# A transformer layer on one core: moving the self attention's products ahead of the scatters of slots

### What does this kernel compute?

```python
x = x + xattn(layernorm(x), ctx_1024, mask)   # 16 heads of 16 over 257 context rows per sequence
x = x + attn(layernorm(x))                    # differential self attention, 8 heads of 2 halves, 32 keys
x = x + ffn(layernorm(x))                     # mixture of 8 experts, the best 2 of each row

# attn
scores = einsum('bqhif,bkhif->ibhqk', qs, ks_) * scale
atts = softmax(scores, axis=-1)
att = atts[0] - diff_weight * atts[1]
o = einsum('bhqk,bkhe->bqhe', att, vs)
rms = rsqrt(mean(o * o, axis=(-2, -1)) + eps)
y = ((o * rms * norm_w) @ Wo.T + bo) * (1 - diff_weight)
```

### Which lines change?

GpSimd makes the spread of a tile's last batch and then the products of the self attention at the end of the tile's own pass, ahead of the two scatters; before, the scatters came first and the products in the next pass, behind that spread and the queries of one batch. VectorE's work on the self scores is cut in two: turning and maxima stand ahead of the first mask of j = 3, the subtraction right behind its last mask and ahead of the slots and of y0. The copy of the second half of the turned probabilities at j = 0 of a closing tile goes from VectorE to ScalarE, behind its second exponential. The last tile's self scores and the code after the loop keep their order.

```diff
@@ GpSimd, body
-                if attend:
-                    spread_batch(t - 1, BT - 1)
                 if cross:
                     prepare_ahead(t, 0)
-                if close:
-                    close_att(t)
-                if cross:
                     spread_batch(t, 0)
...
                     if not is_last(t):
                         prepare_ahead(t, 3)
+                if cross and not is_last(t):
+                    spread_batch(t, BT - 1)
+                if attend and not is_last(t):
+                    close_att(t + 1)
                 if close and not is_last(t):
                     close_slots(t, slots_stored)
@@ ScalarE
+            def turn1(b):
+                act.wait_ge(pT_ps, 2 * b)
+                a.copy(pT[1][:, :, :], bank[5][:, :].rearrange("p (k n) -> p k n", k=KT)).then_inc(pT1_evac, 1)
...
+                        if g == 1 and j == 0 and close:
+                            turn1(b)
@@ VectorE
                 step(w.tensor_reduce(s1_max[:, :], s1[:, :, :], AX.X, ALU.max))
+
+            def attend_centre():
+
                 w.tensor_tensor(s1[:, :, :], s1[:, :, :],
                                 s1_max[:, :].unsqueeze(2).to_broadcast([P, H, S]), ALU.subtract
                                 ).then_inc(s1_ready, 1)
...
+                    if j == 3 and attend and not is_last(t):
+                        attend_softmax(t)
                     mask_scores(t, j, 0)
                     mask_scores(t, j, 1)
-                    if has_prev:
+                    if has_prev and not (j == 0 and close):
                         turn1(b)
...
                     mask_scores(t, j, 2)
                     mask_scores(t, j, 3)
+                    if j == 3 and attend and not is_last(t):
+                        attend_centre()
                     if j == 3 and close:
                         close_slots(t)
...
-                    if j == 3 and attend and not is_last(t):
-                        attend_softmax(t)
```

More of the change, by code:

```diff
@@ L1331, in _ @@
             turn0(B)
-            act.wait_ge(pT_ps, 2 * B)
-            a.copy(pT[1][:, :, :], bank[5][:, :].rearrange("p (k n) -> p k n", k=KT)).then_inc(pT1_evac, 1)
+            turn1(B)
             attend_exp(T - 1)
```

### Where does the old version spend its time?

How to read it: one execution, slowest core, us unless ns; L and a number is a source line. 1 busy time by engine, 2 the same in 40 slices (tenths; PEclk the granted TensorE clock), 3 DMA queues, 4 the chain that set the end, 5 groups by cost and what they waited for, 6 DMA issues and landing times. The chain is left out here.

```text
span 484.4 us, 11401 instructions
## 1 busy us (share of the span) xinstructions
PE 453.9 (94%) x3598; PEld 314.0 (65%) x3598; DVE 279.4 (58%) x1014; ACT 212.8 (44%) x592; POOL 189.3 (39%) x292
## 2 busy tenths in 40 slices
PE   8999999999999999999999999998987999989991
PEld 7777676686677677677676677555644466556651
DVE  4744445668668667667766867978845333333330
ACT  1366555555554654555554545435242233323330
POOL 5321043153253344434534426444452444434422
PEclk9999999999999999999999999999989999989997
DMA  8704604112411511510610015123444565553532
GB/s 246 235 24 140 212 22 156 43 35 79 128 32 48 155 36 32 152 54 22 162 52 24 12 56 163 63 82 89 63 94 120 110 153 138 134 131 83 131 77 22
DMA packets 37266, 46.16 MB, mean 95 GB/s; under 512 B 7928, under 2 KB 29440, under 8 KB 37232
## 3 DMA queue, kind: packets, MB, share of 16 engines
q1 hardware_dynamic: 31968, 39.55, 26.5%
q0 software_dynamic: 4928, 6.05, 8.5%
q10 hardware_dynamic: 336, 0.14, 0.2%
HBM read 39.78 MB, written 6.03 MB: 95 GB/s over the span
## 5 line engine op out<-in xcount | busy, mean ns | idle before, releaser
L1483 DVE CUSTOM_DVE_ANT_0 work<-bank,mask_add 128x257 f32<-128x257 f32 x128 | 49.5, 422 | 66.7 <-PE bank L823 66.3
L1313 ACT ACTIVATE work<-work,s_min 128x257 f32<-128x257 f32 x128 | 64.1, 502 | 36.9 <-DVE s_min L1483 36.7
L737 PE MATMUL bank<-arena,wk 128*128 128x256 f32 x256 | 64.8, 396 | 0.5 <-DMA arena<-in_ctxT 0.5
L751 PE MATMUL bank<-wv,arena 128*128 128x256 f32 x256 | 60.5, 379 | 0.0
L737 PEld LDWEIGHTS bank<-arena,wk 128*128 128x128 f32 x256 | 46.7, 192 | 10.9 <-issue 4.0
L588 POOL DMA_INDIRECT out<-work,ids x23 | 36.6, 1591 | 43.2 <-ACT work L1244 32.0
L751 PEld LDWEIGHTS bank<-wv,arena 128*128 128x128 f32 x256 | 48.6, 190 | 6.6
L1566 DVE TENSOR_TENSOR work<-bank,qT 128x512 f32<-128x512 f32 x23 | 15.9, 690 | 54.6 <-PE bank L894 54.5
L922 PE MATMUL bank<-arena,work 128*128 x184 | 45.5, 392 | 1.9 <-ACT work L1236 1.9
L894 PE MATMUL bank<-arena,zeros 128*128 x92 | 44.2, 604 | 1.2 <-ACT zeros L1221 1.2
L903 PE MATMUL bank<-arena,zeros 128*128 x92 | 44.4, 605 | 0.0
(11 more groups left out here) (229 smaller groups left out, 801.7 us busy)
## 6 DMA issues: line engine op xcount, KB each, us to landing
qT<-expert_bias SPq DMA_DIRECT2D x23, 512.0 KB, 3.9
arena<-in_ctxT SPq DMA_DIRECT2D x32, 256.0 KB, 2.8
arena<-in_gate_w SPq DMA_DIRECT2D x8, 512.0 KB, 4.4
arena<-in_up_w SPq DMA_DIRECT2D x8, 512.0 KB, 5.9
arena<-in_down_w SPq DMA_DIRECT2D x8, 512.0 KB, 8.0
x_all<-in_x SPq DMA_DIRECT2D x4, 256.0 KB, 5.9
expert_x<-xn SPq DMA_DIRECT2D x8, 128.0 KB, 1.8
out<-y SPq DMA_DIRECT2D x8, 128.0 KB, 1.8
```

Source lines behind the costliest of these rows:

```text
L737: ins = mm(bank[0][:, oc * KM:(oc + 1) * KM], wk[:, c, oc * P:(oc + 1) * P], ctx_b[j][:, c, :], start=(c == 0), stop=(c == DC - 1))
L751: ins = mm(bank[1][:, kt * D:(kt + 1) * D], ctx_b[j][:, c, kt * P:(kt + 1) * P], wv[:, c, :], start=(c == 0), stop=(c == DC - 1))
L1313: a.activation(p_exp[i][:, g, :], s_m[g][:, :], ACT.Exp, bias=s_min[:, g:g + 1], scale=-1.0, accum_out=p_sum[i][:, g:g + 1]).then_inc(exp_ ...
L1483: w.tensor_tensor_reduce(out=s_m[g][:, :], in0=bank[2 + g % 2][:, 0:K], in1=mask_add[:, :], scale=1.0, scalar=BIG, op0=ALU.add, op1=ALU.mi ...
```

### How long did it take before?

| | |
|---|---|
| median of 3 runs | 483.14 us (481.57 to 483.15) |
| profiled execution, its own time | 486.14 us |
| its span | 484.4 us |
| TensorE busy | 453.9 us, 94% |
| VectorE busy | 279.4 us, 58% |
| ScalarE busy | 212.8 us, 44% |
| GpSimd busy | 189.3 us, 39% |
| TensorE busy from 60 to 290 us, in the loop | 97 to 98% of each stretch |
| granted clock of TensorE in that stretch | 1.00 |

### Did it help?

Faster: a run takes 0.62% less time than it did.

The changed kernel takes 479.72 us, median of 9 runs (477.26 to 480.98), against 483.14 us of the kernel before in the same session. The ratio is 0.9938 with a 95% interval of 0.9913 to 0.9964, that is 1.7 to 4.2 us less. The profiled execution took 480.98 us, with a span of 479.2 us.

What follows compares the result with a forecast made beforehand. The prediction took TensorE to bound the kernel in the loop, busy 97 to 98%. Waits of 4.0 us won less 1.0 us for the early maxima gave about 3 us, so 479.9 us, range 477.8 to 482.6.

Steps and rivals of the forecast that it cites:

- TensorE's waits are what can be won: In the loop TensorE is busy 97 to 98% of every stretch at granted clock 1.00, so only its own waits can go.
- The two waits, 4.0 us: TensorE's waits in the loop for turned self attention (about 2.1 us) and for keys ScalarE copies out (1.9 us) both go.
- The copy on ScalarE costs nothing: The copy moved to ScalarE falls into its 2.68 us idle ahead of the weighed values, so it costs nothing.
- The price of the early maxima, about 1 us: At j = 3 the first mask slips by some 0.2 us, with TensorE's second scores close behind: about 1 us in six tiles.
- The sum, about 3 us: Over the kernel, 4.0 us won from TensorE's two waits less 1.0 us for the early maxima: about 3 us.
- The scatters later do no harm: GpSimd's scatters come later but are wanted only in the next tile; no cost was counted.

### Why was the prediction right?

The prediction said 479.9 us (477.8 to 482.6), faster; 479.72 was measured. The mechanism is the one that it gave. That the two numbers lie 0.2 us apart is luck: nine runs of the changed kernel lay between 477.26 and 480.98 us, and the terms of the forecast erred by more than that and against each other.

**The main cause.** A tile in the middle of the loop takes 36.64 us instead of 37.59, because TensorE no longer waits there for the keys that ScalarE copies out (1.9 us in five tiles before) nor for the turned self attention (2.1 us in four). Both come from one chain, from the self scores over maxima, exponentials, sums, products and turning, which the change starts earlier on VectorE and lets pass ahead of the scatters on GpSimd. Neither of these two does it alone. Beside a kernel before of 482.65 us, with VectorE's part put back a tile took 37.46 us and the kernel 482.96 us, ratio 1.0017 (0.9990 to 1.0043); with GpSimd's part put back, 37.84 us and 486.47 us, ratio 1.0081 (1.0045 to 1.0117). With both and the copy left on VectorE a tile took 36.99 us and the kernel 481.14 us, ratio 0.9969 (0.9942 to 0.9995), so the copy's move gave the last 0.35 us.

**TensorE's waits are what can be won.** The prediction held that TensorE bounds the loop and only its own waits can go. Right. TensorE idled 1.08 us in 41 us of the loop before and 0.16 after, and the loop became 3.58 us shorter, from 227.06 to 223.48 us, inside the 1.7 to 4.2 us of the timed runs.

**The two waits, 4.0 us.** The prediction took the listed idle time of both waits as what their end would give. Right that both go, but each stretch gave more than was listed: from the keys to the scores TensorE gained 0.48 us a tile where 0.40 was listed, from the scores to the weighing 0.69 us where 0.52 was listed. The rest is overlap. The changed kernel starts the weighing at 199.13, 0.18 us ahead of the end that the profile gives the matmuls before it (198.66 + 0.65; such ends are modelled); a matmul that waits starts behind that end. And of the 0.69 us, 0.32 come only with the copy's move: with the copy back on VectorE the stretch took 4.16 us, against 3.84 in the changed kernel and 4.53 before.

**The copy on ScalarE costs nothing.** Right: it took 0.56 us at 197.76 and ScalarE still waited 1.49 us behind it, where it had waited 2.68. What the prediction did not see is that the move is also worth something. Once the products are early, VectorE and no longer GpSimd holds the turning back, and a copy of 0.69 us in front of it costs 0.35 us per tile.

**The price of the early maxima, about 1 us.** The prediction let the first mask slip by some 0.2 us in six tiles. Right in kind, too small in size: the stretch from the self scores to the next batch's keys became 0.25 us longer in a tile, 1.5 us in six. The first mask started 1.25 us behind the start of its scores instead of 0.83, and the matmuls behind it took 1.00 us instead of 0.66. With the maxima moved behind the masks the stretch was as long as before.

**The sum, about 3 us.** From the first weighing on, the stretches gained 2.28 us (keys to scores) and 3.12 (scores to weighing) and lost 1.19 (self scores to keys), over five tiles. The loop's last tile then took 0.74 us more, of which 0.53 is a wait of TensorE for gathered expert rows, which the prediction did not have. With 0.11 us won elsewhere that makes the 3.58.

**The scatters later do no harm.** Right as far as the traces show. The first starts at 196.79 in the changed kernel instead of 192.80, and no wait for a scatter shows in the loop. The gather that TensorE waits for in the last tile was issued without waiting for one.

**What the prediction left open.** It took the two reorderings as one thing. The run with GpSimd's part put back shows that the rest of the change by itself makes the kernel slower: the subtraction stands ahead of the slots, so the scatters wait for it, and the products wait for the scatters.

### What carries over to other kernels?

A chain over several engines becomes shorter only if each engine on it lets it pass: work that is ready early on one engine waits on the next behind what stands there first, and the wait comes back at the far end, as with GpSimd's scatters put first again (TensorE waited 0.99 us instead of 0.52). Before moving work ahead on an engine, look at what is pushed back and who waits for it: 1.4 us of turning and maxima, put ahead of an addition that had 0.47 us to spare, saved 0.25 us and cost a wait of 1.01 us, so that a tile took 37.67 us instead of 36.64. A loop whose middle tiles repeat their time to 0.02 us in one trace tells changes of 0.1 us per tile that the timed runs cannot, but its first and last tiles go otherwise, and what it shows has to be checked against the timed runs.

### What did the runs show of the hardware?

Work that was ready stood behind work that waited on the same engine, and this made and unmade the gain. The Trainium skill (PSUM — Partial Sum Buffer, section "Engine vs sequencer instructions") says that "ScalarE/VectorE/GpSimdE queues are strict FIFO". The trace agrees: in the changed kernel ScalarE's copy of the keys starts 2.03 us behind the start of their product (191.21 to 193.24); in the kernel before ScalarE stood 2.38 us in front of the exponentials that waited for their scores, and the copy behind them started 3.60 us behind the product (191.46 to 195.06). With the centring put back it stood there 2.38 us again.

VectorE's multiplication that makes the factors, 128x16, took 0.24 to 0.31 us in the six places of the kernel before where GpSimd's multiplication of the queries ran beside it (196.23 and 196.36 above), and 0.17 us in the other two. In the changed kernel, where none ran beside it, it took 0.17 to 0.18 us in all eight. With GpSimd's old order it took 0.17 us beside a scatter's issue, and 0.22 in the one place where the queries ran beside it. The 0.13 us are as much as a tile of the run with the late centring was shorter than before (37.46 against 37.59), and there the products started 0.58 us behind the start of the scores instead of 0.71. No run isolated it. A smaller one, 128x8 (`lg_c`), shows it more strongly in the kernel before: 1.05 us at 183.45, where a GpSimd multiplication ran from 182.56 to 184.47, and 0.23 us at 298.38, where none did.

In the profiled execution of the kernel before, the granted clock of TensorE fell behind the loop. From its windows and its timeline:

```profile
431.00:438.00 7.00, 5.10 (x17) 3.75 (x17) 1.39 (x2) 1.43 (x3) 0.99 (x1) 0.76 0.44 110
```

```profile
433.03 0.44 PE L878 MATMUL bank<-ident,mask_i 128*128 128x128 f32 x2 [1.90 <-DMA mask_i<-expert_x,ids]
433.31 3.46 PE L922 MATMUL bank<-arena,work 128*128 x8
```

TensorE had waited 1.90 us for gathered rows, and the eight matmuls behind that wait took 3.46 us instead of 1.89, so at 1.2 instead of 2.4 GHz for most of them. From 357 to 363 us the clock had fallen too, to 0.72 on average, behind waits of 0.99 and 0.66 us. The profiled execution of the changed kernel has no such fall between the loop and its last blocks; that is a part of the 3.08 us by which it is shorter there, and the code there is the same in both kernels. The run with GpSimd's old order has two such falls, to 0.72 on average in 359 to 365 and 377 to 383 us.
